# Second attention's output tile by tile, the next norm in its own buffer, first weight tiles split a stage ahead

### Which function is being tuned?

```python
# second cross-attention: 16 heads of 32, keys masked
q, k, v = heads(H @ Wq) * 32 ** -0.5, heads(T @ Wk), heads(T @ Wv)
attn = softmax(q @ k.T + (1.0 - mask) * finfo.min)
out = (attn @ v) @ Wo
# retention: q, k, v, wo of 512 x 512, a scan over tokens between the projections and wo
k = k / max(norm(k), 1e-12)
...
# channel mix
xr, xk = mu_r * x + (1 - mu_r) * x_prev, mu_k * x + (1 - mu_k) * x_prev
out = sigmoid(xr @ W_r.T) * (square(relu(xk @ W_k.T)) @ W_v.T)
```

### Which lines change?

In the second attention the copy-out of a group writes the hi and lo parts itself (two VectorE operations). `output(i)` multiplies one token tile by `Wo` into a bank that `ahead` has left: tiles 0, 1, 2 in groups 11, 12, 13, the last behind all groups. `update(i)` adds it to `x` and takes the statistics of the next norm. The normalised tokens go to a buffer `z_next` that outlives the stage, and the retention stage starts with transposes. The key/value load of a batch is issued as two halves, the first once the scores of the batch two before are done. `HeadWeights` loads and splits the first four weight tiles of the next stage. The retention stage finishes its output tile by tile and normalises for the last stage in the same way; hi parts there are written by ScalarE, and `psec` lies in `z_next`.

```diff
+class HeadWeights:
+    def load(self, sp, sources, stage):
+        for i, src in enumerate(sources[:self.TILES]):
+            n = self.TILES * stage + i
+            if n >= 2:
+                sp.wait_ge(self.split, n - 1)
+            sp.dma_start(self.raw[:, n % 2, :], src).then_inc(self.loaded[n % 2], 16)
+    def gpsimd(self, pool, stage):
+        for i in range(self.TILES):
...
+            pool.tensor_scalar(hi, raw, 1.0, 0.0, ALU.mult, ALU.add).then_inc(self.hi_done, 1)
+            pool.wait_ge(self.hi_done, n + 1)
+            pool.tensor_tensor(lo, raw, hi.bitcast(F32), ALU.subtract).then_inc(self.split, 1)
 class NextNorm:
+    def normalise(self, dve, t, i, done):
+        self.inverse(dve, t, i)
+        dve.wait_ge(self.inv, i + 1)
+        dve.tensor_scalar(core.z[:, t, :], core.x[:, t, :], core.ln_mv[:, t, 0:1], core.ln_rs[:, t:t + 1], ...
 # KeyedAttention, SyncE
-                    if p >= 2:
-                        sp.wait_ge(o_ps, groups * (p - 1))
-                    sp.dma_start(kv[:, p % 2, :, :], ahead.kv_d[ahead.ORDER[p]]).then_inc(kv_in[p % 2], 16)
+                    for i, used in ((0, s_ps), (1, o_ps)):
+                        if p >= 2:
+                            sp.wait_ge(used, groups * (p - 1))
+                        n = slice(4 * i, 4 * i + 4)
+                        sp.dma_start(kv[:, p % 2, n, :], ahead.kv_d[ahead.ORDER[p]][:, n, :]).then_inc(kv_in[p % 2], 16)
...
+                    if p == 4:
+                        self.head.load(sp, self.next_weights, 0)
 # TensorE
+                def output(i):
+                    pe.wait_ge(ahead.copied, B * ahead.UNITS)
+                    pe.wait_ge(wo_lo_done, n_ch)
+                    pe.wait_ge(o_done, 2 * groups * (i + 1))
+                    if i >= 2:
+                        pe.wait_ge(y_done, i - 1)
+                    n = slice(TILES[i] * P, (TILES[i] + 1) * P)
+                    for ch in range(n_ch):
+                        last = three_passes(pe, core.bank[AHEAD[i % 2]][:, :], (o_hi[:, ch, n], o_lo[:, ch, n]), ...
+                    last.then_inc(y_ps, 1)
                 for G in range(ALL):
...
+                    if G in (11, 12):
+                        output(TILE_AT[G])
                     transposes(G)
                     ahead.tensor(pe, AHEAD, 4 * second)
+                    if G == 13:
+                        output(TILE_AT[G])
                     values(G)
-                for ch in range(n_ch):
...
-                    for t in range(NT):
+                output(NT - 1)
 # VectorE
-                    dve.tensor_copy(q_all[:, 2 * g:2 * g + 2, S * b:S * b + S], core.bank[BO] ...
+                    dve.tensor_copy(o_hi[:, at[0], at[1]], out).then_inc(o_hi_done, 1)
+                    dve.wait_ge(o_hi_done, G + 1)
+                    dve.tensor_tensor(o_lo[:, at[0], at[1]], out, o_hi[:, at[0], at[1]].bitcast(F32), ...
+                        if G - 1 in TILE_AT:
+                            update(TILE_AT[G - 1])
                 copy_out(ALL - 1)
...
+                for i in range(NT - 1):
+                    next_norm.normalise(dve, TILES[i], i, next_z)
+                update(NT - 1)
+                next_norm.normalise(dve, TILES[NT - 1], NT - 1, next_z)
 # GpSimd
+                pool.wait_ge(ahead.ps, ahead.UNITS * (B - 1))
+                self.head.gpsimd(pool, 0)
 # retention_stage: no norm at its start; TensorE and ScalarE at its end, GpSimd
-            for c in range(NC):
-                for t in range(NT):
...
+            for cs, t in tail_order(NC):
+                n = slice(t * P, (t + 1) * P)
+                for c in cs:
...
+                if cs[-1] == NC - 1:
+                    last.then_inc(out_ps, 1)
+                act.activation(zT_hi[:, c, :], yT[:, c, :], ACT.Copy).then_inc(y_hi, 1)
+            pool.wait_ge(z_lo, NC)
             stream.gpsimd(pool)
+            head.gpsimd(pool, 1)
+            next_norm.vector(dve, update, x_done, next_z)
 # channel_stage: no norm at its start
+            pool.wait_ge(lo_done, 2)
             stream.gpsimd(pool)
```

More of the change, by code:

```diff
@@ L103, in close_stage, with __init__, open, take @@
     core.stage_semaphores = []
+class HeadWeights:
+    TILES = 4
+    def __init__(self, core, hi, lo):
+        nc = core.nc
+        self.hi, self.lo = hi, lo
+        self.loaded = [nc.alloc_semaphore(name=f"head_loaded{i}") for i in range(2)]
+        self.hi_done, self.split = nc.alloc_semaphore(name="head_hi"), nc.alloc_semaphore(name="head_split")
+    def open(self, core, keep):
+        self.raw = keep.enter_context(core.nc.sbuf_tensor("head_raw", [P, 2, 512], F32, side="right"))
+    def load(self, sp, sources, stage):
[6 more added lines that the diff above has]
+        for i in range(self.TILES):
+            n = self.TILES * stage + i
+            raw, hi, lo = self.raw[:, n % 2, :], self.hi[:, i, :], self.lo[:, i, :]
+            pool.wait_ge(self.loaded[n % 2], 16 * (n // 2 + 1))
+            pool.tensor_scalar(hi, raw, 1.0, 0.0, ALU.mult, ALU.add).then_inc(self.hi_done, 1)
+            pool.wait_ge(self.hi_done, n + 1)
+            pool.tensor_tensor(lo, raw, hi.bitcast(F32), ALU.subtract).then_inc(self.split, 1)
+    def take(self, pe, stage, i):
+        pe.wait_ge(self.split, self.TILES * stage + i + 1)
+        return self.hi[:, i, :], self.lo[:, i, :]
 class NextNorm:
@@ L890, with __init__ @@
     GROUPS = N_CH // 2
-    def __init__(self, core, ahead, w_q, w_o, mask):
-        self.core, self.ahead, self.w_q, self.w_o, self.mask = core, ahead, w_q, w_o, mask
+    def __init__(self, core, ahead, head, next_weights, w_q, w_o, mask):
+        self.core, self.ahead, self.head, self.next_weights = core, ahead, head, next_weights
+        self.w_q, self.w_o, self.mask = w_q, w_o, mask
     def run(self):
@@ L1080, in _ @@
                     ahead.scalar(act, AHEAD, second)
-                for ch in range(n_ch):
-                    act.wait_ge(o_done, groups * (B - 1) + ch // 2 + 1)
-                    act.activation(o_hi[:, ch, :], q_all[:, ch, :], ACT.Copy).then_inc(o_hi_done, 1)
+                for i in range(NT):
+                    next_norm.scalar(act, TILES[i], i)
             @block.gpsimd
@@ L1159, in transpose_to_chunks @@
         for t in range(NT):
-            if c == 0:
+            if c == 0 and src_ready is not None:
                 pe.wait_ge(src_ready, base + t + 1)
@@ L1835, in _, with retention_tiles, channel_tiles, retention_stage @@
             next_norm.vector(dve, update, y_done)
-def retention_stage(core, wq_d, wk_d, wv_d, wo_d):
+def retention_tiles(wq_d, wk_d, wv_d, wo_d):
+    return [c for w in (wk_d, wq_d, wv_d, wo_d) for c in rows_of(w)]
+def channel_tiles(wr_d, wk_d, wv_d):
+    return [c for w in (wk_d, wr_d, wv_d) for c in rows_of(w)]
+def retention_stage(core, head, tiles, next_tiles):
     nc, x = core.nc, core.x
@@ L1858, in sb @@
             return ctx.enter_context(nc.sbuf_tensor(f"rn_{name}", shape, dt))
-        stream = WeightStream(core, ctx, "rn_w", [c for w in (wk_d, wq_d, wv_d, wo_d) for c in rows_of(w)])
-        z = sb("z", [P, NT, D])
-        zT, qT, kT, vT = [sb(s, [P, NC, TOK]) for s in ("zT", "qT", "kT", "vT")]
+        stream = WeightStream(core, ctx, "rn_w", tiles[head.TILES:])
+        z = core.z
+        qT, kT, vT = [sb(s, [P, NC, TOK]) for s in ("qT", "kT", "vT")]
         zT_hi, zT_lo = sb("zT_hi", [P, NC, TOK], F32R), sb("zT_lo", [P, NC, TOK], F32R)
@@ L1906, in _ @@
             stream.sync(sp)
+            sp.wait_ge(w_used, head.TILES)
+            head.load(sp, next_tiles, 1)
         @block.tensor
         def _(pe):
-            transpose_to_chunks(pe, core, TR, z, z_done, 0, tr_ps)
+            transpose_to_chunks(pe, core, TR, z, None, 0, tr_ps)
             for i in range(3):
@@ L1914, in _ @@
                         pe.wait_ge(z_lo, j + 1)
-                    hi, lo = stream.take(pe, NC * i + j)
+                    hi, lo = take(pe, NC * i + j)
                     for c in range(NC):
@@ L1973, in _ @@
                     last.then_inc(y_ps, 1)
-            for c in range(NC):
[L1975 to L1982, removed]
+            for cs, t in tail_order(NC):
+                n = slice(t * P, (t + 1) * P)
+                for c in cs:
+                    if t == 0:
+                        pe.wait_ge(y_lo, c + 1)
+                    last = three_passes(pe, core.bank[4 + t][:, :], (zT_hi[:, c, n], zT_lo[:, c, n]),
+                                        take(pe, 3 * NC + c), c == 0, c == NC - 1)
+                if cs[-1] == NC - 1:
+                    last.then_inc(out_ps, 1)
         @block.scalar
         def _(act):
-            norm.scalar(act, core.const("eps"))
             for c in range(NC):
                 act.wait_ge(tr_ps, c + 1)
-                act.activation(zT[:, c, :], core.bank[TR[c]][:, :], ACT.Copy).then_inc(tr_act, 1)
+                act.activation(zT_hi[:, c, :], core.bank[TR[c]][:, :], ACT.Copy).then_inc(z_hi, 1)
```

(75 more changed lines are left out.)

118 lines of the change are left out of this document (65 added, 53 removed).

### Where does the old version spend its time?

How to read it: one execution, slowest core, us unless ns; L and a number is a source line. 1 busy time by engine, 2 the same in 40 slices (tenths; PEclk the granted TensorE clock), 3 DMA queues, 4 the chain that set the end, 5 groups by cost and what they waited for, 6 DMA issues and landing times. The chain is left out here.

```text
span 1189.2 us, 18291 instructions
## 1 busy us (share of the span) xinstructions
PE 1117.5 (94%) x7382; PEld 842.9 (71%) x7382; DVE 551.4 (46%) x1134; ACT 469.3 (39%) x888; POOL 249.8 (21%) x237
## 2 busy tenths in 40 slices
PE   7999999999999999998999999998899986798958
PEld 6667777777777777787877887674477764578846
DVE  5012222222224444436464226767245556667687
ACT  4333333354443333431103222754356666145221
POOL 0001111000000000403344650950010000473253
PEclk9999999999999999999999999999999998899979
DMA  8023323142423332507222315440835532220031
GB/s 320 22 91 136 144 89 142 54 162 89 162 89 116 123 112 90 196 27 254 77 80 78 93 51 215 175 149 37 327 127 203 213 134 81 72 70 1 1 98 45
DMA packets 57988, 141.11 MB, mean 119 GB/s; under 512 B 5296, under 2 KB 14640, under 8 KB 53296
## 3 DMA queue, kind: packets, MB, share of 16 engines
q1 hardware_dynamic: 46816, 110.31, 26.9%
q10 hardware_dynamic: 11088, 29.63, 6.7%
HBM read 101.12 MB, written 38.80 MB: 118 GB/s over the span
## 5 line engine op out<-in xcount | busy, mean ns | idle before, releaser
L194 PE MATMUL bank<-ahead_ctx_hi,ahead_w_hi 128*128 128x512 f32 x384 | 160.7, 418 | 10.8 <-DVE ahead_w_lo L794 8.0
L194 PE MATMUL bank<-ahead_ctx_hi,ahead_w_lo 128*128 128x512 f32 x384 | 151.7, 395 | 0.0
L194 PE MATMUL bank<-ahead_ctx_lo,ahead_w_hi 128*128 128x512 f32 x384 | 151.5, 394 | 0.0
L825 DVE CUSTOM_DVE_ANT_0 xa_prob<-bank,xa_bias 128x512 f32<-128x512 f32 x64 | 41.7, 689 | 173.9 <-PE bank L606 164.0
L194 PEld LDWEIGHTS bank<-ahead_ctx_hi,ahead_w_hi 128*128 128x128 f32 x384 | 73.1, 190 | 55.9 <-issue 33.1
L410 ACT ACTIVATE xa_v<-bank 128x512 f32<-128x512 f32 x64 | 38.4, 600 | 174.2 <-PE bank L194 174.2
L194 PE MATMUL bank<-xa_wv_hi,ahead_ctx_hi 128*128 128x512 f32 x256 | 104.5, 408 | 0.0
L194 PE MATMUL bank<-xa_wv_lo,ahead_ctx_hi 128*128 128x512 f32 x256 | 101.2, 395 | 0.0
L194 PE MATMUL bank<-xa_wv_hi,ahead_ctx_lo 128*128 128x512 f32 x256 | 101.0, 394 | 0.0
L281 ACT ACTIVATE ahead_staging<-bank 128x512 f32<-128x512 f32 x64 | 38.1, 595 | 141.9 <-PE bank L194 137.1
L194 PEld LDWEIGHTS bank<-ahead_ctx_hi,ahead_w_lo 128*128 128x128 f32 x384 | 72.8, 190 | 16.0
(11 more groups left out here) (302 smaller groups left out, 2366.6 us busy)
## 6 DMA issues: line engine op xcount, KB each, us to landing
ahead_staging<-in_ff_w SPq DMA_DIRECT2D x32, 512.0 KB, 4.4
ahead_kv_d<-ahead_staging ACTq DMA_DIRECT2D x64, 256.0 KB, 2.0
xa_kv<-ahead_kv_d SPq DMA_DIRECT2D x8, 2048.0 KB, 8.2
xa_ctx_raw<-in_ctxT SPq DMA_DIRECT2D x32, 256.0 KB, 3.4
ahead_ctx_d<-ahead_ctx_hi SPq DMA_DIRECT2D x6, 1024.0 KB, 5.6
ahead_ctx_d<-ahead_ctx_lo SPq DMA_DIRECT2D x6, 1024.0 KB, 7.5
ahead_ctx_hi<-ahead_ctx_d ACTq DMA_DIRECT2D x6, 1024.0 KB, 7.9
ahead_ctx_lo<-ahead_ctx_d ACTq DMA_DIRECT2D x6, 1024.0 KB, 10.8
```

The source lines that it names most:

```text
L194: last = pe.matmul(out, lhsT[i], rhs[j], start=start and n == 0, stop=stop and n == 2)
L825: dve.tensor_tensor_reduce(prob[:, slot, :], core.bank[BS[r]][:, :], bias[:, :], -scale, 3.0e38, ALU.add, ALU.min, neg_max[:, slot:slot + ...
```

### How long did it take before?

| What | Before |
|---|---|
| Median of 3 runs (range) | 1187.73 us (1187.28 to 1188.55) |
| Profiled execution: time, span | 1191.02 us, 1189.2 us |
| TensorE busy (share of span) | 1117.5 us (94%) |
| VectorE busy | 551.4 us (46%) |
| ScalarE busy | 469.3 us (39%) |
| GpSimd busy | 249.8 us (21%) |
| Mean granted TensorE clock | 0.977 |
| 972 to 1010 us: TensorE busy, clock | 27.04 us of 38.00, 0.82 |
| 1010 to 1024.5 us | 12.82 us of 14.50, 0.88 |
| 1024.5 to 1035.6 us | 4.38 us of 11.10, 0.69 |
| 1118 to 1130 us | 10.92 us of 12.00, 0.86 |
| 1130 to 1149 us | 6.42 us of 19.00, 0.70 |
| 1149 to 1189.2 us | 36.34 us of 40.20, 0.92 |

### Did it help?

The kernel now needs 0.55% less time.

The change makes the kernel 0.55% faster: 1181.19 us (median, 1179.36 to 1182.00) beside 1187.51 us for the kernel before, a ratio of 0.9945 with a 95% interval of 0.9929 to 0.9961. Timed once more beside other kernels it took 1182.09 us, ratio 0.9936 (0.9913 to 0.9959). About 17 us were forecast; some 6 to 7 came.

What follows compares the result with a forecast made beforehand. TensorE was taken to set the time in most of the kernel, but not where the change acts. Two stage starts gain and the attention loses: 1187.7 - 10 - 9 + 2.3 = 1171 us, between 1163 and 1178.

Steps and rivals of the forecast that it cites:

- the two stage starts: Starts of the retention stage's projections and of the last stage: 10 us and 9 us less.
- only 2.3 had been set aside: Loss term in the sum, for the second attention: net 2 to 3 us lost, entered as 2.3.
- GpSimd's splits move to times with slack: Early weight tiles' splits on GpSimd: moved to times with slack, with no cost entered in the sum.
- The 36.4 us of matmuls behind stay: Last stage, behind its first matmul: the 36.4 us of matmuls were to stay as before.
- Net, 2 to 3 us are lost: Second attention's last groups: about 6 us more VectorE work and matmuls, against the last mask some 3.5 us earlier.
- The rival that the prediction named: SyncE's order: early loads ahead of mask and key/value load stall batches over 20 us, about 1192; slower's chance 0.03.
- about 6 had been put down: Attention's last groups: three additions and statistics, a second copy-out operation per group, three tiles of matmuls: about 6 us more.
- the 3.5 us put down for the last mask alone: Second attention: key/value load in halves puts the last mask, VectorE's 4.21 us wait, some 3.5 us earlier.
- I count 10: Last values to next projection, 25.5 us: 10 to 12 less, a lower clock may take 2 back; 10 counted.
- 13 to 15 us: Left behind the last values: one output tile, its addition and norm, stage change, sixteen transposes, one split.
- The second start: Retention stage's end to last stage's first matmul, 19.0 us: one tile's tail and transposes remain, about 10; 9 less.

### Why was the prediction wrong: the moved splits had no slack?

The change makes the kernel 6 to 7 us faster (ratio 0.9945, interval 0.9929 to 0.9961), and 17 us were forecast. The main cause: the two stage starts gained what was forecast and more, but 15.0 us were lost in three other places, for which only 2.3 had been set aside: 5.8 us in the second attention, 3.8 us ahead of the scan, 5.4 us in the last stage. The starts gained 15.4 and 9.4 us in the first trace, where 10 and 9 were forecast; in a second trace of the same kernel they gained 12.9 and 7.8, and the three losses were 6.4, 1.6 and 3.9. In all three places the loads or splits of weight tiles stand in the way of other work. With the early loads put behind the mask that they had held up, the last stage's early splits put at the end of the retention stage, and four of VectorE's casts in the last stage given to ScalarE, the kernel took 1169.17 us beside 1182.09 for the change and 1189.21 for the kernel before.

**The step that failed: "GpSimd's splits move to times with slack".** GpSimd had slack; VectorE, which works beside it, had none. Ahead of the scan, four splits for the last stage slowed VectorE and put off GpSimd's first masked product by 2.5 us (counted from the end of ScalarE's copies), and VectorE's negation of four chunks, which now fell beside the last split and that product, took 6.03 us instead of 1.43. The stretch to the scan's end grew from 40.8 us to 42.5 in one trace and to 44.6 in another, in which TensorE's granted clock was 0.92 on average and not 1.00. So 1.6 us are the splits' own, and the other 2.2 came with the lower clock. With the splits moved to the stage's end it was 40.8 us again.

**"The 36.4 us of matmuls behind stay": they did not.** From the first to the last matmul the last stage took 41.9 us (40.4 in the second trace). Before, the first mix came some 10 us after GpSimd's first split, and a block of splits was over when the matmuls began. Now the mixes come 13.5 us earlier and all eight remaining splits fall beside them. A cast of 0.43 us took up to 1.41 and a subtraction of 0.69 up to 1.66, the lo parts came late, and TensorE waited 0.32, 1.04 and 2.18 us for them inside the stage and ran some matmuls behind these waits at the lower clock. That GpSimd stretches these operations was shown by keeping it quiet during the mixes: all durations there went to 0.43 and 0.69 us. That alone did not shorten the stage, since TensorE then waited 5.8 us for the first split weight tile. Four casts given to ScalarE took 2.8 to 4.3 us off it.

The Trainium skill's page "SBUF — State Buffer", section "Who interferes with whom", states that VectorE's casts can compete with GpSimd, and that its operations with two SBUF inputs do so with a GpSimd instruction that reads SBUF, for ports that both engines share, and that the loser blocks. The trace agrees as to which operations slow down: casts went from 0.43 to 1.41 us, subtractions of two SBUF inputs from 0.69 to 1.66. That they wait for a port is not seen in a trace.

**"Net, 2 to 3 us are lost" in the attention: 5.8 were.** The rival that the prediction named, that the early loads stand in SyncE's order ahead of a mask, came true once: 10.17 us in the loads, a mask 10.89 us late for VectorE, 4.89 us of idle TensorE. Its size was put at over 20 us or nothing; a single batch was not weighed. With the loads behind that mask this stretch was 155.6 us, 5.6 shorter, and the kernel took 1177.47 us beside 1190.27 for the kernel before. The net of the other terms was then 0.2 us over the 155.4 of before, not 2.3. The added work was near its forecast: with all four output tiles behind the last group the stretch was 5.4 us shorter, where about 6 had been put down for the early tiles and the second copy-out operation. The key/value load in halves brought more than the 3.5 us put down for the last mask alone: in one piece again it cost 5.3 us in this stretch and 4.0 in the kernel's time. VectorE had waited 23.5 us for six masks of this attention before, and waited 4.7 us with halves and the loads moved.

**The first start, "I count 10": the mechanism was half right.** What is left behind the last values was put at 13 to 15 us (the terms named for it add up to 11 to 13) and is 10.1, 12.7 in a second trace. But the early output tiles do not bring it. With all four tiles behind the last group the groups got 5.4 us shorter and the way to the projection 7.0 us longer. The 8.5 us that remain of the gain without early tiles (25.5 to 17.0) came with the per-tile additions and norm, the hi parts straight from the banks, the first weight tiles split ahead (without them the first projection waited 1.58 us for its weights) and normalising without GpSimd beside it (0.55 us a tile, 1.03 before). No run separates these.

**The second start was right, within the scatter.** From the first output matmul to the first matmul of the last stage 29.8 us became 20.9, 9 less as forecast, and 22.5 in a second trace. The order of the output tiles gives 2 us or more of them: with the output computed chunk by chunk over all tiles again, TensorE's wait at the stage change grew from 5.1 to 7.1 us.

### What carries over to other kernels?

Before moving an engine's work to a time when that engine is idle, ask who else is busy then: the early loads and splits, made while GpSimd was idle, cost more on VectorE and in SyncE's order than the early weights brought (without any early weight tiles the kernel took 1179.46 us, 2.6 less than with them as placed). In a queue that issues in order, a wait holds all loads behind it (four early loads kept a mask back for 10 us here); put what nobody needs soon behind what is needed next. When a stage start gets shorter, look again at the stage behind it: work that was done under cover of the old wait now runs against the critical path.

### What did the runs show of the hardware?

VectorE and GpSimd side by side slow each other, and the sizes are plain here: casts of 128x512 took 0.426 to 0.428 us with GpSimd idle and 0.72 to 1.41 us beside its splits. GpSimd paid less: its subtraction took 1.26 to 1.30 us alone and up to 1.81.

The granted clock decides some 2 us at such joints, and the same kernel comes out either way. In two traces of the change as made the last twelve output matmuls of the second attention took 3.0 us at a granted clock of 1.00 (0.23 us apart) and 5.4 us at 0.50 (0.43 apart), the two levels of 2.4 and 1.2 GHz, with waits of 0.95 and 0.94 us ahead of them. Ahead of the scan it was the other way round: the trace that was faster at the first joint lost 2.2 us at the second. So a difference of 2 us between single stretches of two traces says little, unless a wait names the cause.
